# One key stack without zeros, read as 64-row tiles, in a two-layer cross-attention kernel on eight Trainium2 cores

## Chip, cores and metric

The kernel runs on the 8 cores of one Trainium2 chip, one batch element on each core; the cores exchange nothing. The metric is the device time in microseconds of the slowest core, as the median of several runs.

## What is computed

Per core, x is 512 tokens x 256 features and ctx is 64 tokens x 256. Layer 0 is cross-attention to ctx and an FFN; layer 1 is causal self-attention with rotary embedding, cross-attention to ctx and an FFN. All attention has 16 heads of 16. Cut to what matters here:

```python
def layer0(x, ctx):                      # no layer norm
    x = x + attn(x @ Wq + bq, ctx @ Wk + bk, ctx @ Wv + bv) @ Wo + bo
    return x + gelu(x @ W1 + b1) @ W2 + b2

def layer1(x, ctx):
    h = ln(x)
    q, k, v = rope(h @ sa_wq + sa_bq), rope(h @ sa_wk + sa_bk), h @ sa_wv + sa_bv
    x = x + attn(q, k, v, causal=True) @ sa_wo + sa_bo            # the self-attention
    q, k, v = rope(ln(x) @ ca_wq + ca_bq), rope(ctx @ ca_wk + ca_bk), ctx @ ca_wv + ca_bv
    x = x + attn(q, k, v) @ ca_wo + ca_bo
    return x + gelu(ln(x) @ fc1_w + fc1_b) @ fc2_w + fc2_b
```

## The kernel before, in words

The 512 tokens are four tiles of 128, worked on as two halves of 256. Matmuls run in fp32r; what needs more precision is split into a high part (a rounded copy, by ScalarE) and a low part (the rest, by VectorE or GpSimd), and three products are summed (high x high, high x low, low x high): weights in "wsplit", activations in "turn" and "hid".

For attention the split is folded into the contraction. A head has four slots of 16 rows (SLOTS, HR = 64 rows in all): for queries high, low, high and a shift row, for keys high, high, low and a one. Two heads make 128 rows, a pair. "hi" and "lo" write the slots in token-major form, and "qflip" and "kflip" transpose them (TensorE, L947) and copy a bank of four pairs to `qstack` and `kstack`. In the self-attention a query matmul must see one head only. Before the change this is done with zeros: `kstack` exists twice, `kstack0` holds the even heads in rows 0 to 63 and zeros below, `kstack1` the odd heads in rows 64 to 127 and zeros above. "clear_keys" (L1532, GpSimd) writes all zeros once, when the memory, which layer 0 uses for its weights and its context, is free: after "rows" of layer 0, "cflip" and "cvals" of layer 2, and "mask". Each "kflip" then copies two halves of 64 rows (L1169 on ScalarE, L1427 on VectorE), and each matmul with keys is 128 rows deep.

The self-attention of a half goes by four groups g of four heads. "peak" (TensorE) multiplies queries with keys, with the queries stationary, into a bank, adds the causal mask by a bf16 matmul of an identity with `mask` (last matmul of each bank), and VectorE reduces the bank to the negative maximum (L1444). "shift" transposes the maxima, ScalarE copies them, and the SP queue writes them by DMA into the shift row of `qstack` ("maxrow"). "score" (or "dscore", for banks on the diagonal) multiplies keys (stationary) with queries; ScalarE takes exp of the whole bank (L1185); on the diagonal GpSimd zeroes what is masked (L1624). "weigh" multiplies the values with the exps in four column tiles of 32, and "weighed" copies the result out. In layers 0 and 2 the context attention does the same with "cpeak", "cscore" and "cweigh" (tiles of 64 x 32), whose stack `kctx` keeps its zeros in both versions.

Which matmuls share a PSUM bank is written in SCORE_BANKS and PEAK_BANKS, one list per half, with entries (head of the group, key or query tile, first column, columns): before, half 0 has three banks per group for either kind (two of two heads x 256 columns, one of four heads x 128), half 1 has eight peak banks (one head each, 384 or 512 columns) and seven score banks.

No order is written by hand. The class Plan lays down steps with their dependencies and buffers (lay_down, attention, self_scores, ffn), and order_steps plays them through with assumed costs (KINDS, OTHERS, QUERIES_ONLY): at each moment an engine takes the startable step with the longest way to the end plus a favour for half 0 and a hand-set LEAN. MOVED says which steps run on another engine than usual. The result is a fixed program per engine, and each engine waits only by semaphores. Buffers (8 banks, 6 probs, 4 hid, and so on) are assigned in the same play. All input DMAs, "wload" among them, and "maxrow" are issued by SP in that order.

Of the kernel before, what the change touches and what calls it, by code (L numbers as in the profile page):

```python
# [10 lines left out]

# [3 lines left out]
F32 = mybir.dt.float32  # L15
# [6 lines left out]
P = 128  # L22
# [35 lines left out]
    [[(0, 1, 0, 256), (1, 1, 256, 256)], [(2, 1, 0, 256), (3, 1, 256, 256)],  # L58
     [(j, 0, 128 * j, 128) for j in range(4)]],
# [33 lines left out]
    "clear_keys": [("pool", 3.5)], "mask": [("dve", 0.5)],  # L93
# [17 lines left out]
    "kflip": [("pe", 0.45), ("act", 0.48), ("dve", 0.6)],  # L111
# [20 lines left out]

OTHERS = {
    ("qflip", "dve"): [("pe", 0.46), ("dve", 0.6)],
    ("kflip", "act"): [("pe", 0.43), ("act", 0.96)], ("kflip", "dve"): [("pe", 0.43), ("dve", 1.2)],
# [13 lines left out]
    ("base", 0, 1): "dve", ("base", 2, 0): "dve", ("clear_kctx", 0): "pool", ("clear_kctx", 2): "pool",  # L149
    ("clear_max",): "pool", ("clear_vals", 1): "pool", ("clear_vals", 2): "pool", ("fbase", 0, 1): "dve",  # L150
    ("fbase", 2, 0): "dve", ("hid", 0, 0, 0): "dve", ("hid", 0, 0, 1): "dve", ("hid", 0, 0, 2): "dve",
    ("hid", 0, 0, 4): "dve", ("hid", 0, 0, 5): "dve", ("hid", 0, 0, 6): "dve", ("hid", 0, 0, 7): "dve",
    ("hid", 0, 1, 0): "dve", ("hid", 0, 1, 1): "dve", ("hid", 0, 1, 2): "dve", ("hid", 0, 1, 3): "dve",
    ("hid", 0, 1, 4): "dve", ("hid", 0, 1, 5): "dve", ("hid", 0, 1, 6): "dve", ("hid", 0, 1, 7): "dve",
    ("hid", 2, 0, 0): "dve", ("hid", 2, 0, 1): "dve", ("hid", 2, 0, 2): "dve", ("hid", 2, 0, 4): "dve",
    ("hid", 2, 0, 6): "dve", ("hid", 2, 0, 7): "dve", ("hid", 2, 1, 0): "dve", ("hid", 2, 1, 1): "dve",
    ("hid", 2, 1, 2): "dve", ("hid", 2, 1, 3): "dve", ("hid", 2, 1, 4): "dve", ("hid", 2, 1, 5): "dve",
    ("hid", 2, 1, 6): "dve", ("kflip", 1, 0, 0, 0): "dve", ("kflip", 1, 0, 1, 0): "act",
    ("kflip", 1, 0, 1, 1): "act", ("kflip", 1, 1, 0, 0): "act", ("kflip", 1, 1, 0, 1): "act",
    ("kflip", 1, 1, 1, 0): "act", ("kflip", 1, 1, 1, 1): "act", ("lo", 0, 0, 0): "pool", ("lo", 0, 0, 1): "pool",  # L160
    ("lo", 0, 1, 0): "pool", ("lo", 0, 1, 1): "pool", ("lo", 2, 0, 0): "pool", ("lo", 2, 0, 1): "pool",
    ("qflip", 0, 0, 1, 0): "dve", ("qflip", 0, 1, 0, 1): "dve", ("qflip", 0, 1, 1, 0): "dve",
    ("qflip", 0, 1, 1, 1): "dve", ("qflip", 1, 0, 1, 1): "dve", ("qflip", 1, 1, 0, 0): "dve",
    ("qflip", 1, 1, 0, 1): "dve", ("qflip", 1, 1, 1, 0): "dve", ("qflip", 1, 1, 1, 1): "dve",
    ("qflip", 2, 0, 1, 1): "dve", ("qflip", 2, 1, 0, 1): "dve", ("rope", 2, 0, 0): "pool", ("rope", 2, 0, 1): "pool",
    ("rope", 2, 1, 1): "pool", ("ropeadd", 1, 0, 0): "pool", ("ropeadd", 1, 0, 1): "pool",
    ("ropeadd", 1, 1, 1): "pool", ("sine", 1, 1, 1): "dve", ("sine", 2, 0, 0): "dve", ("sine", 2, 1, 0): "dve",
    ("up", 2, 0, 3): "act", ("up", 2, 1, 0): "act", ("up", 2, 1, 3): "act", ("up", 2, 1, 5): "act",
    ("wsplit", "cq1", 0): "dve", ("wsplit", "w10", 1): "dve", ("wsplit", "w10", 2): "dve",
    ("wsplit", "w20", 0): "dve", ("wsplit", "w20", 1): "dve", ("wsplit", "w20", 2): "dve",  # L170
    ("wsplit", "w20", 3): "dve", ("wsplit", "w21", 0): "dve", ("wsplit", "w21", 1): "dve",
    ("wsplit", "w21", 3): "dve", ("wsplit", "wo0", 0): "dve", ("wsplit", "wq0", 0): "dve",
    ("wsplit", "wq1", 0): "dve",
}

HOP = {"act": 0.2, "dve": 0.18, "pe": 0.26, "pool": 0.17, "sp": 0.15, "dma": 0.0, "lat": 0.0, None: 0.2}
OWN_HOP = 0.07
START = 0.65
SWITCH = 3.0
FAVOUR = 5.73  # L180

LEAN = {
    ("cflip", (2,)): -50, ("clear_kctx", (0,)): -10, ("clear_keys", (1,)): 20, ("const", "ck0"): 150,
    ("const", "ck1"): -15, ("const", "cols"): 5, ("const", "ctx"): 100, ("const", "ctx_cos"): -3,
    ("const", "ctx_rows"): 50, ("const", "cv0"): 20, ("const", "cv1"): -100, ("const", "ident"): 250,
    ("const", "rope_cos"): -20, ("const", "row_q0"): 200, ("const", "rows_late"): -150, ("cscore", (0, 0)): -10,
    ("cscore", (0, 1)): -13, ("cscore", (2, 0)): 14, ("csplit", (2,)): -10, ("cvals", (2,)): 100,
# [11 lines left out]
TABLE_LOAD = 1.4  # L199
TABLE = {"cscore": "exp", "dscore": "exp", "score": "exp", "up": "gelu"}  # L200


def parts_of(step):

    if step[0] in QUERIES_ONLY and step[1] != 1:
# [53 lines left out]
class Plan:  # L259
# [18 lines left out]
    def lay_down(self):  # L278
# [41 lines left out]
        for p in range(2):  # L320
            add(("clear_keys", p), early)
# [120 lines left out]
    def order_steps(self):  # L442
# [7 lines left out]
        def way_through(s, part):  # L450
            return sum(price(s, n) + HOP[e] for n, (e, _) in enumerate(parts_of(s)) if n >= part)

# [1232 lines left out]
```

## Time and profile before

| | us |
|---|---|
| median of 3 runs (slowest core) | 212.05 |
| lowest and highest run | 210.19, 212.19 |
| profiled execution: span of core 5 | 207.9 |
| spans of the 8 cores | 207.1, 207.1, 206.9, 203.9, 206.8, 207.9, 207.7, 207.5 |
| TensorE busy on the profiled core | 183.3 (88%) |
| VectorE, ScalarE, GpSimd busy | 151.6, 114.2, 72.3 |

The profile gives the time of its own execution as spans alone, from a core's first to its last instruction; the runs' times also hold what lies around the span. A row of a timeline is: start, duration, engine, line, operation, tiles (written <- read), count, and in brackets the idle time before it with what ended it. Matmuls overlap in the pipeline, so the distance between starts tells their price, not the duration. PE is TensorE's matmul, PEld its weight load, DVE VectorE, ACT ScalarE, POOL GpSimd. The profile names the two operands of a matmul as moving, stationary or the other way round; `bank<-kstack,qstack` are the peaks, `bank<-qstack,kstack` the scores, `bank<-mask,ident_bf` the masks, `bank<-probs,vself` is "weigh".

### The profile page before, as it was taken

The numbers are of one execution on the slowest core, as the hardware profiler recorded it, in microseconds if no ns is written. First come the engines' busy times: TensorE is split into PE (matmuls) and PEld (weight loads), VectorE is DVE, ScalarE is ACT, GpSimd is POOL, SyncE is SP. The second block draws the span as 40 slices with busy tenths as digits, with TensorE's granted clock in tenths as the row PEclk, the third lists the DMA queues.
The fourth block names the chain that finished last, engine by engine and source line by source line (L and its number), as shares of the span: only waits on it lengthen the run. The fifth ranks groups of instructions, "written<-read, shape, count | busy, mean of one in ns | idle before, by whom it ended". The sixth has DMA issues, their size and how long they took to land. (4 is left out here: it accounts for less than half of the span.)

```text
span 207.7 us, 4151 instructions; the slowest of 8 cores (203.9 to 207.9 us)
## 1 busy us (share of the span) xinstructions
PE 183.3 (88%) x1572; PEld 158.6 (76%) x1574; DVE 151.6 (73%) x330; ACT 114.2 (55%) x238; POOL 72.3 (35%) x94
## 2 busy tenths in 40 slices
PE   0298999999769996999979999999987999899992
PEld 0187997699669995999948576576676797799992
DVE  0338998778774889997997998815698785677541
ACT  2237668864202615574779944797454846734440
POOL 8015402182923046563363521234471301051000
PEclk9999999999988999699999999999999999999999
DMA  6998716443000000302102000000000000000101
GB/s 116 193 302 240 213 51 190 118 116 90 0 0 0 3 0 2 100 6 52 51 3 73 29 4 1 5 1 0 3 2 0 3 0 3 0 0 3 51 0 51
DMA packets 9426, 10.78 MB, mean 52 GB/s; under 512 B 1376, under 2 KB 8000, under 8 KB 9408
## 3 DMA queue, kind: packets, MB, share of 16 engines
q1 hardware_dynamic: 9408, 10.53, 18.6%
q8 instruction: 12, 0.20, 0.4%
q14 instruction: 6, 0.05, 0.1%
HBM read 9.97 MB, written 0.52 MB: 51 GB/s over the span
## 5 line engine op out<-in xcount | busy, mean ns | idle before, releaser
L1185 ACT ACTIVATE probs<-bank 128x512 f32<-128x512 f32 x56 | 29.7, 601 | 10.1 <-PE bank L814 10.0
L1213 ACT ACTIVATE gelu<-bank,cols 128x256 f32<-128x256 f32 x32 | 15.0, 475 | 27.3 <-PE bank L814 27.1
L1444 DVE TENSOR_REDUCE neg_max<-bank 128x1 f32<-128x384 f32 (+3 forms) x44 | 25.1, 630 | 1.8 <-PE bank L814 1.8
L814 PE MATMUL bank<-down_w_hi,hid_hi 128*128 128x256 f32 x64 | 19.3, 302 | 3.2 <-DVE hid_lo L1479 3.2
L1473 DVE CAST hid_hi<-gelu 128x256 fp32r<-128x256 f32 x28 | 15.0, 536 | 9.7 <-ACT gelu L1213 9.7
L1624 POOL TENSOR_SCALAR_AFFINE_SELECT probs<-probs 128x256 f32<-128x256 f32 (+1 forms) x24 | 12.6, 529 | 22.0 <-ACT probs L1185 21.4
L814 PE MATMUL bank<-down_w_lo,hid_hi 128*128 128x256 f32 x64 | 18.9, 295 | 0.0
L814 PE MATMUL bank<-down_w_hi,hid_lo 128*128 128x256 f32 x64 | 18.7, 293 | 0.0
L814 PE MATMUL bank<-turned_hi,up_w_hi 128*128 128x256 f32 x64 | 18.3, 286 | 0.1
L814 PE MATMUL bank<-turned_hi,up_w_lo 128*128 128x256 f32 x64 | 17.9, 280 | 0.0
L814 PE MATMUL bank<-turned_lo,up_w_hi 128*128 128x256 f32 x64 | 17.9, 280 | 0.0
L814 PE MATMUL bank<-kstack,qstack 128*128 128x256 f32 (+3 forms) x64 | 17.3, 375 | 0.1
L1479 DVE TENSOR_TENSOR hid_lo<-gelu,hid_hi 128x256 fp32r<-128x256 f32 x28 | 14.0, 499 | 2.4 <-ACT hid_hi L1213 1.5
L814 PEld LDWEIGHTS bank<-down_w_hi,hid_hi 128*128 128x128 f32 x64 | 13.1, 204 | 3.4 <-DVE hid_lo L1479 3.4
L814 PE MATMUL bank<-qstack,kstack 128*128 128x256 f32 (+1 forms) x96 | 14.9, 291 | 0.0
L947 PE MATMUL bank<-ident,split 128*128 128x128 f32 x96 | 14.2, 287 | 0.2 <-POOL split L1589 0.2
L814 PEld LDWEIGHTS bank<-qstack,kstack 128*128 128x128 f32 x96 | 12.3, 190 | 2.5 <-issue 1.4
L1152 ACT ACTIVATE split<-raw 128x512 fp32r<-128x512 f32 x12 | 7.5, 629 | 12.2 <-DVE raw L1359 6.5
L1497 POOL TENSOR_TENSOR sine<-raw,rope_sin 128x512 f32<-128x512 f32 (+1 forms) x5 | 5.9, 1181 | 20.6 <-DVE raw L1359 20.6
L814 PEld LDWEIGHTS bank<-down_w_hi,hid_lo 128*128 128x128 f32 x64 | 13.0, 204 | 0.0
L814 PEld LDWEIGHTS bank<-down_w_lo,hid_hi 128*128 128x128 f32 x64 | 13.0, 203 | 0.0
L1336 DVE TENSOR_TENSOR turned_lo<-bank,turned_hi 128x256 fp32r<-128x256 f32 x20 | 7.9, 419 | 6.7 <-ACT turned_hi L1135 6.4
(169 smaller groups left out, 534.5 us busy)
## 6 DMA issues: line engine op xcount, KB each, us to landing
stage<-in_w SPq DMA_DIRECT2D x16, 256.0 KB, 3.1
rows_bc<-in_rows SPq DMA_DIRECT2D x1, 896.0 KB, 7.8
stream<-in_x SPq DMA_DIRECT2D x2, 256.0 KB, 5.2
stage<-in_wq SPq DMA_DIRECT2D x2, 256.0 KB, 4.3
ctx_ck<-in_ck SPq DMA_DIRECT2D x2, 256.0 KB, 6.2
ctx_rows<-in_ctx_rows SPq DMA_DIRECT2D x1, 512.0 KB, 8.0
stage<-in_wo SPq DMA_DIRECT2D x2, 256.0 KB, 6.0
ctx_cv<-in_cv SPq DMA_DIRECT2D x2, 256.0 KB, 6.8
```

The lines of the kernel that those rows point to most:

```text
L814: return nc.tensor.matmul(out, stationary, moving, start=start, stop=stop, **kw)
L947: last = nc.tensor.transpose(out[:, n * P:(n + 1) * P], src[:, at:at + 2, :, :].rearrange("p h s e -> p (h s e)"), ident[:])
L1152: last = nc.scalar.activation(split_of(l, h, i)[:, :, 0:3:2, :].bitcast(F32R), twice(raw_of(step)[:, 0:D]), ACT.Copy)
L1185: last = nc.scalar.activation(probs[u][:], src[:], ACT.Exp, scale=SCALE)
L1213: last = nc.scalar.activation(into[:], src[:, 0:TH], ACT.Gelu_apprx_tanh, bias=col("b11" if l else "b10", c))
L1336: last = nc.vector.tensor_tensor(turned[h][1][:, :, at], src[:, 0:D].rearrange("p (k n) -> p k n", k=KT), turned[h][0][:, :, at].bitcast(F ...
L1444: last = nc.vector.tensor_reduce(neg_max[h][:, i, j:j + n], src[:, 0:n * width].rearrange("p (a k) -> p a k", a=n), AX.X, ALU.max, negate= ...
L1473: last = nc.vector.tensor_copy(hid[u][0][:], gelu[u][:])
L1479: last = nc.vector.tensor_tensor(hid[u][1][:], gelu[u][:], hid[u][0][:].bitcast(F32), ALU.subtract)
L1497: return nc.gpsimd.tensor_tensor(two(out), two(raw_)[:, :, ::-1, :], sin.unsqueeze(1).to_broadcast([raw_.shape[0], raw_.shape[-1] // HD, 2 ...
L1624: last = nc.gpsimd.affine_select(out=t, in_=t, compare_op=ALU.is_ge, fill=0.0, base=0, pattern=[[0, len(entries)], [1, P]], channel_multip ...
```

## The change

- `kstack` is one tile of 128 rows: even heads in rows 0 to 63, odd heads in rows 64 to 127, no zeros. "clear_keys" and its memsets are gone; "kflip" copies a bank as a whole on one engine and waits itself for what "clear_keys" waited for. A tile `spare` keeps the memory layout.
- Matmuls of peaks and scores read 64 rows of both stacks, with tile position (0, 0) or (64, 0). The mask matmul stays as it is.
- A bank holds heads of one row half only (heads p and p + 2), so the next bank has the other half. Half 0 has four banks per group for either kind (two of 2 x 256 and two of 2 x 128 columns), half 1 has eight peak banks as before and eight score banks (six of 2 x 256, two of 2 x 128). "exp" and the zeroing read the columns used.
- The order is found anew: other costs in order_steps (per-shape TensorE times, what an engine adds at the end of a step and on the way to another, a price for VectorE and GpSimd on their shared port), another MOVED, another LEAN (some 190 entries for 70), FAVOUR 33.06 for 5.73.

```diff
 SCORE_BANKS = [
-    [[(0, 0, 0, 256), (1, 0, 256, 256)], [(2, 0, 0, 256), (3, 0, 256, 256)],
-     [(j, 1, 128 * j, 128) for j in range(4)]],
-    [[(2 * m, k, 0, 256), (2 * m + 1, k, 256, 256)] for k in range(3) for m in range(2)]
-    + [[(j, 3, 128 * j, 128) for j in range(4)]],
+    [[(p, k, 0, 256 - 128 * k), (p + 2, k, 256 - 128 * k, 256 - 128 * k)] for k in range(2) for p in range(2)],
+    [[(p, k, 0, 256 if k < 3 else 128), (p + 2, k, 256 if k < 3 else 128, 256 if k < 3 else 128)]
+     for k in range(4) for p in range(2)],
 ]
 PEAK_BANKS = [
-    [[(0, 1, 0, 256), (1, 1, 256, 256)], [(2, 1, 0, 256), (3, 1, 256, 256)],
-     [(j, 0, 128 * j, 128) for j in range(4)]],
+    [[(p, i, 0, 128 * (i + 1)), (p + 2, i, 128 * (i + 1), 128 * (i + 1))] for i in (1, 0) for p in range(2)],
     [[(j, i, 0, 384 + 128 * i)] for i in range(2) for j in range(4)],
 ]
...
-        kstack = [sb(f"kstack{p}", [P, PAIRS, T], F32R) for p in range(2)]
+        kstack = sb("kstack", [P, PAIRS, T], F32R)
+        sb("spare", [P, PAIRS, T])
...
+        def head_rows(j):
+            return slice(HR * (j % 2), HR * (j % 2 + 1))
...
-                        mm(out[:, at:at + n_keys], qstack[h][:, t, i * P:(i + 1) * P],
-                           kstack[j % 2][:, t, 0:n_keys], n == 0, False)
+                        mm(out[:, at:at + n_keys], qstack[h][head_rows(j), t, i * P:(i + 1) * P],
+                           kstack[head_rows(j), t, 0:n_keys], n == 0, False, (HR * (j % 2), 0))
...
-                        last = mm(out[:, at:at + n_q], kstack[j % 2][:, t, k * P:(k + 1) * P],
-                                  qstack[h][:, t, TH - n_q:TH], n == 0, n == len(entries) - 1)
+                        last = mm(out[:, at:at + n_q], kstack[head_rows(j), t, k * P:(k + 1) * P],
+                                  qstack[h][head_rows(j), t, TH - n_q:TH], n == 0, n == len(entries) - 1,
+                                  (HR * (j % 2), 0))
...
-                    for p in range(2) if last_engine(step) == "act" else range(1):
-                        act.wait_ge(*end_of("pool", ("clear_keys", p)))
-                        rows_ = slice(HR * p, HR * (p + 1))
-                        last = nc.scalar.activation(kstack[p][rows_, 4 * g:4 * g + 4, n * P:(n + 1) * P],
-                                                    src[rows_, :].rearrange("p (a n) -> p a n", a=4), ACT.Copy)
+                    for end in ends_under_kstack():
+                        act.wait_ge(*end)
+                    last = nc.scalar.activation(kstack[:, 4 * g:4 * g + 4, n * P:(n + 1) * P],
+                                                src[:].rearrange("p (a n) -> p a n", a=4), ACT.Copy)
...
-                elif kind == "clear_keys":
-                    p = step[1]
...
-                    last = nc.gpsimd.memset(kstack[p][:].bitcast(F32), 0.0)
```

## Rows read from the trace of the kernel before

**Rows 1.** Spans of the cores and the clock granted to each.

```profile
core 5: 207.9 us, clock 0.982
```

**Rows 2.** The chain that ended last, core 5: start, us, what.

```profile
113.65 0.60 ACT kstack L1169
...
114.30 4.67 PE bank L814 x38
```

**Rows 3.** Busy time by stretch: PE, PEld, DVE, ACT, POOL, granted clock, DMA share, GB/s.

```profile
60.30:63.80 3.50, 3.50 (x19) 3.50 (x19) 1.13 (x3) 0.47 (x1) 0.00 (x0) 0.51 0.00 0
...
114.00:147.00 33.00, 32.95 (x328) 22.39 (x320) 23.52 (x50) 23.74 (x53) 11.62 (x21) 1.00 0.03 10
```

**Rows 4.** Timeline of TensorE: four of its waits, in brackets.

```profile
59.44 0.39 PE L814 MATMUL bank<-down_w_hi,hid_hi 128*128 128x256 f32 x1 [3.21 <-DVE hid_lo L1479]
...
83.84 1.63 PE L947 MATMUL bank<-ident,key_split 128*128 128x128 f32 x8 [2.30 <-DVE key_split L1415]
...
106.00 1.25 PE L947 MATMUL bank<-ident,key_split 128*128 128x128 f32 x8 [1.37 <-DVE key_split L1415]
...
151.75 0.38 PE L814 MATMUL bank<-wo_hi,turned_hi 128*128 128x256 f32 x1 [0.56 <-DVE turned_lo L1336]
```

**Rows 5.** Timeline of GpSimd and VectorE around the memset.

```profile
51.81 6.97 POOL L1532 MEMSET kstack<- 128x4096 f32 x2 [0.28 <-DVE stream L1466]
...
53.95 4.97 DVE L1473 CAST hid_hi<-gelu 128x256 fp32r<-128x256 f32 x1 [1.48 <-ACT gelu L1213]
59.30 0.29 DVE L1473 CAST hid_hi<-gelu 128x256 fp32r<-128x256 f32 x1
```

**Rows 6.** kstack's copies (ns min/median/max, first and last start); qstack's group.

```profile
L1169 ACT ACTIVATE kstack<-bank x13: 571/592/597, 86.1 to 113.7; 64x512 fp32r<-64x512 f32 x13
L1427 DVE CAST kstack<-bank x3: 674/694/695, 86.4 to 88.6; 64x512 fp32r<-64x512 f32 x3
...
L1161 ACT ACTIVATE qstack<-bank 128x512 fp32r<-128x512 f32 x13 | 7.5, 592 | 6.0 <-PE bank L947 6.0
```

**Rows 7.** Timeline of TensorE: a 64-row group behind 128-row ones; transposes in stream.

```profile
44.72 0.60 PE L909 MATMUL bank<-ident,heads_out 128*128 128x128 f32 x4
45.25 0.71 PE L870 MATMUL bank<-ident,key_split 64*128 64x64 f32 x8
...
109.90 1.04 PE L947 MATMUL bank<-ident,split 128*128 128x128 f32 x8
110.77 1.04 PE L947 MATMUL bank<-ident,key_split 128*128 128x128 f32 x8
```

**Rows 8.** Timeline of TensorE: peaks, mask, weigh and scores of half 1.

```profile
115.62 0.23 PE L814 MATMUL bank<-mask,ident_bf 128*128 128x128 bf16 x1
115.66 0.47 PE L814 MATMUL bank<-kstack,qstack 128*128 128x512 f32 x1
115.98 0.23 PE L814 MATMUL bank<-mask,ident_bf 128*128 128x128 bf16 x1
116.14 0.89 PE L814 MATMUL bank<-probs,vself 128*32 128x256 f32 x16
...
132.08 0.64 PE L814 MATMUL bank<-probs,vself 128*32 128x256 f32 x8
132.65 0.96 PE L814 MATMUL bank<-qstack,kstack 128*128 128x256 f32 x6
133.55 0.43 PE L814 MATMUL bank<-probs,vself 128*32 128x128 f32 x8
```

**Rows 9.** Timeline of TensorE: the peaks of one group of half 0.

```profile
91.63 0.48 PE L814 MATMUL bank<-kstack,qstack 128*128 128x256 f32 x2
...
91.99 0.64 PE L814 MATMUL bank<-kstack,qstack 128*128 128x128 f32 x4
92.47 0.39 PE L814 MATMUL bank<-mask,ident_bf 128*128 128x512 bf16 x1
```

**Rows 10.** Groups by shape: busy us, mean ns of one, idle before.

```profile
L1185 ACT ACTIVATE probs<-bank 128x512 f32<-128x512 f32 x56 | 29.7, 602 | 10.1 <-PE bank L814 10.0
```

More of the change, by code:

```diff
@@ L318, in lay_down @@
                          deps=[("wload", w, j), ("const", "cols"), ("const", "rows_late")])
-        early = [("rows", 0, h, i) for h in range(HALVES) for i in range(TPH)] + [("cflip", 2), ("cvals", 2)]
-        for p in range(2):
-            add(("clear_keys", p), early)
         for l in range(3):
@@ L369, in attention @@
                     k = ("kflip", 1, h, i, g)
-                    bank(k, *[e for e, _ in parts_of(k)[1:]], deps=[("lo", *s), ("clear_keys", 0), ("clear_keys", 1)])
+                    early = [("rows", 0, hh, t) for hh in range(HALVES) for t in range(TPH)] + [("cflip", 2), ("cvals", 2)]
+                    bank(k, last_engine(k), deps=[("lo", *s)] + early)
         if l == 1:
@@ L493, in hop, with port_wait @@
         def hop(e, to):
-            return 0.0 if "lat" in (e, to) else OWN_HOP if e == to else HOP[to]
+            return 0.0 if "lat" in (e, to) else TAIL[e] + HOP[to]
+        def port_wait(e, s):
+            other = "pool" if e == "dve" and s[0] in SHARED else "dve" if e == "pool" else None
+            return max(0.0, held[other] - now) if other else 0.0
         def after(time, what, *about):
@@ L503, in ended @@
                 after(time, "free")
-                after(time + HOP[None], "end", e, s)
+                after(time + TAIL[e] + HOP[None], "end", e, s)
             if part + 1 < len(parts_of(s)):
@@ L511, in ended @@
                 return
-            after(time + HOP[None], "end", None, s)
+            after(time + TAIL[e] + HOP[None], "end", None, s)
             for u in users[s]:
@@ L679, in latest, with ends_under_kstack @@
             return most.values()
-        def kflip_ends(h, t, g):
-            return [end_of(e, ("kflip", 1, h, t, g)) for e, _ in parts_of(("kflip", 1, h, t, g))[1:]]
+        def head_rows(j):
+            return slice(HR * (j % 2), HR * (j % 2 + 1))
+        def ends_under_kstack():
+            ends = [end_of("dve", ("rows", 0, h, i)) for h in range(HALVES) for i in range(TPH)]
+            ends += [end_of("dve", ("cflip", 2)), end_of("act", ("cflip", 2)), end_of("dve", ("cvals", 2)),
+                     end_of("dve", ("mask",))]
+            return latest(*ends)
         def readers_before(pool, step):
@@ L963, in _ @@
                     queries = [last_end(("qflip", 1, h, t, g // 2)) for t in range(TPH)]
-                    keys = [end for hh in range(h + 1) for t in range(TPH) for end in kflip_ends(hh, t, g // 2)]
+                    keys = [last_end(("kflip", 1, hh, t, g // 2)) for hh in range(h + 1) for t in range(TPH)]
                     for end in latest(*queries, *keys):
@@ L1184, in _ @@
                     u = unit("probs", step)
-                    last = nc.scalar.activation(probs[u][:], src[:], ACT.Exp, scale=SCALE)
+                    width = sum(columns_of(step)) if kind != "cscore" else 512
+                    last = nc.scalar.activation(probs[u][:, 0:width], src[:, 0:width], ACT.Exp, scale=SCALE)
                 elif kind == "cweigh":
@@ L1423, in _ @@
                     n = tokens_of(h, t)
-                    for p in range(1 if ("act", step) in plan.position else 0, 2):
-                        dve.wait_ge(*end_of("pool", ("clear_keys", p)))
-                        rows_ = slice(HR * p, HR * (p + 1))
-                        last = nc.vector.tensor_copy(kstack[p][rows_, 4 * g:4 * g + 4, n * P:(n + 1) * P],
-                                                     src[rows_, :].rearrange("p (a n) -> p a n", a=4))
+                    for end in ends_under_kstack():
+                        dve.wait_ge(*end)
+                    last = nc.vector.tensor_copy(kstack[:, 4 * g:4 * g + 4, n * P:(n + 1) * P],
+                                                 src[:].rearrange("p (a n) -> p a n", a=4))
                 elif kind == "values":
```

161 lines of the change are left out of this document (104 added, 57 removed), and 13 rows, old and new, of tables (LEAN, MOVED).

## The prediction, made without seeing the result

> **What bounds the kernel now.** I read the spans of all cores first: seven of eight are within 1.1 us of each other, so one core may stand for all, and I follow core 5, the longest [rows 1]. The runs' median, 212.05 us, is 4.15 us above that span; this I take as constant and add at the end. The chain of work that ended last [rows 2] then shows where time is made: from 114.30 on it stays on TensorE, up to 146 us, and again from 180 to 204.5. The table of stretches [rows 3] says the same: TensorE is busy in 32.95 of the 33 us from 114 to 147, while VectorE has 23.5 and ScalarE 23.7. So what counts is TensorE's own time: the time that its instructions take, and the time in which it stands or is granted half of its clock. The latter, from 12 us on: it waits 3.21 us for hid_lo, 2.30 and 1.37 us ahead of transposes, 2.3 us in seven waits between 147 and 160 (0.56 the longest) [rows 4], 0.18 and 0.69 us in two later ones. Behind the two longest, the granted clock is 0.51 over 3.5 us with TensorE busy all along (from 60.3 [rows 3], and likewise from 84.2): the level of 1.2 GHz, at which half of 3.4 us is lost, 1.7 us each. Together 10.0 + 3.4 = 13.4 us can be won back; all the rest is instructions, a first wait for loads and a tail.
>
> **The zeros.** GpSimd's two memsets of kstack run 6.97 us from 51.81. VectorE's cast of hid_hi, started at 53.95, takes 4.97 us and ends as the memset ends; the same cast takes 0.29 us elsewhere [rows 5]. TensorE's 3.21 us wait is for the hid_lo behind it, and the slow clock follows it. Without the memsets this pair goes: 3.2 + 1.7 = 4.9 us. What is late next there is ScalarE's GELU, which itself waits for TensorE, so TensorE runs on. Bounds: 0 (something else stops it) and 4.9; I take 4.9. The new waits of kflip (rows of layer 0, cflip and cvals of layer 2, mask) are what the memset waited for, over by 51.8 us, while the first kstack copy is at 86.1: nothing.
>
> **The copies.** Sixteen half copies (13 of 592 ns on ScalarE, 3 of 694 ns on VectorE) [rows 6] become eight whole ones, four on each; a whole one costs as a half one does, since qstack's 128x512 copies take 592 ns [rows 6]. ScalarE is spared (13 - 4) x 0.59 = 5.3 us, VectorE pays one copy, 0.7 us. This lies beside TensorE except ahead of 114.30 [rows 2], where kstack copies end the chain; I count it with the gaps below.
>
> **The peaks.** Each bank of peaks is key matmuls and then one mask matmul. With 64-row tiles the keys have another array shape than the mask, which stays 128 rows deep. What does a change of shape cost? [rows 7]: four 128-row transposes start at 44.72, the 64-row group follows at 45.25; eight such transposes take 0.87 us from 109.90 on, 0.109 each, so the step from the last one is 0.53 - 3 x 0.109 = 0.20 us, 0.09 more than in stream. For the shape of 32 columns it is the same: a run of six score matmuls between two such groups takes 0.90 us [rows 8] where six in stream take 6 x 0.118 = 0.71. From a mask to the next keys it is 0.04 us in one shape, but 0.16 to the 32-column shape [rows 8]. So entering the keys costs 0.12 us, and leaving them 0.09: 0.21 us per bank. Half 1 has 32 banks, before and after: 32 x 0.21 = 6.7 us. Half 0: before, per group, 0.36 + 0.36 + 0.52 = 1.24 us (from 91.63 to 91.99, and 0.48 to the mask with 0.04 behind it [rows 9]); now four banks, two of 0.36 + 0.26 (the mask of 256 columns streams 0.05 longer, uncovered) and two of about 0.30 + 0.26: 2.36 us, 1.12 more, times 4 = 4.5 us. Peaks: +11.2 us; bounds 0 (no stall between these two shapes) and 15 (48 banks at 0.31, with the weight load behind each stall uncovered for 0.1 as well). I take 11.2, as the three steps between 64 and 128 rows that the trace has in stream all show the stall.
> The Trainium skill, "TensorEngine Tiling (Array Packing)", Tiling Modes, Key Properties, states it for every matmul, not only for transposes: to change the tiling mode drains the array. The trace agrees where it can, 0.20 us instead of 0.11. By the rule the peaks cost the 11.2 us of the sum; without it, nothing.
>
> **The scores.** 96 matmuls with zero rows stand in 15 runs between 99.9 and 145.5 us. By the order of before, a run that starts behind 128-row work or ends at such work (also the mask) pays a stall; a run that goes on into peaks saves one: net 8 x 0.19 = 1.5 us. Against it, score banks b and b+1 now sit in different row halves and different PSUM banks. Do such matmuls run beside each other? For column tiles the trace says yes: eight of 256 columns take 0.57 us with their stall, 0.07 each [rows 8]. For row tiles alone there is no row; bounds 0 and one 0.118 us per matmul pair. Where two banks are adjacent, the last of one goes beside the first of the next: 48 banks less 15 runs = 33 times 0.115 = 3.8 us, which I take. The number of exps goes from 44 to 48, but 16 of them are half as wide: ScalarE pays at most 4 x 0.60 = 2.4 us [rows 10], and the reduces of half 0 and the selects go by more and narrower banks as well; all of it lies beside TensorE.
>
> **The order.** Every step can move, and "up" steps with a second GELU on ScalarE go from 4 to 13, which takes a cast of 0.29 to 0.54 us off VectorE; FFN stretches are bound by TensorE already, so nothing. What an order can win is the waiting left: 2.30 + 1.7 + 1.37 + 2.3 + 0.18 + 0.69 = 8.5 us. The wait at 106.00 is behind VectorE, which gains slack as TensorE gets slower there; the one at 83.84 stands behind a long key_split [rows 4] that runs beside GpSimd, and the new costs count that neighbour; between 147 and 180 few other steps exist to fill in. I take 60%, 5.1 us; bounds 0 and 8.5.
>
> **Sum.** 207.9 - 4.9 + 11.2 + 1.5 - 3.8 - 5.1 = 206.8 us span; + 4.15 = 211.0 us, 0.5% below before. Two large numbers cancel, and that is the forecast: no change that can be told (a measurement of this kernel tells about 1%).
>
> **Rivals.** *No stall* between 64-row keys and the mask: -12.7 us, so 198.3; the 1.4 us wait at 106 is then not absorbed: about 200. For it: the trace has no matmul with a 64-row tile at a given position, only transposes. Against it: rows 7.
> *Slower: the row tiles do not meet.* The score banks are emptied by one exp each, 0.60 us [rows 10], while TensorE fills a pair in four times 0.118 us or less; once banks are scarce they come one at a time, other shapes step between the halves of a pair, and the gain turns into stalls. Price: the 3.8 us lost, and nine more runs x 0.19 = 1.7: 216.5 us. It decides once TensorE's added time exceeds what gaps give back by 2.1 us. The same number stands for the case that pairs are adjacent and still run one after the other. For it: in cweigh, tiles of both row halves already alternate and the time is explained by columns alone. Against: runs of 12 matmuls exist.
> The Trainium skill, "TensorE: Matmul & The Clock Gate", Part 3, says that small-K matmuls in distinct row groups run concurrently with starts some 4 ns apart. By it alone every pair would fold up, which is my 3.8 us or, with heads alternating inside a pair too, more; no row of this trace has it for rows alone.
> *The clock falls in the peaks.* TensorE's streaming share of a 512-column bank falls from 0.27 of 0.36 us to 0.27 of 0.57. Each stretch of half clock as in [rows 3] costs 1.7 us; three of them, 216.1. Against: here it fell only behind waits of over 2 us.
>
> **Chances.** Forecast 0.45 (its own range 207 to 215), no stall 0.17, tiles do not meet 0.22, clock 0.08, else 0.08. Faster by over 1% (below 209.9): 0.17 + 0.17 + 0.04 = 0.38. Slower by over 1% (above 214.2): 0.08 + 0.18 + 0.08 + 0.02 = 0.36. Within 1%: 0.26. Range: 201 leaves out half of the first rival, 217.5 the worst of the others.
>
> **What would show it.** Mask to next keys at 0.16 instead of 0.04 us and keys to mask 0.07 longer, 0.57 instead of 0.36 us per 512-column bank (wrong: 0.36); starts of score matmuls of neighbouring banks a few ns apart (wrong: 0.118 everywhere); no cast over 2 us on VectorE near 54 us and granted clock 1.00 there; TensorE's waits from 12 us on at about 3.4 us in sum. A chain that lies on VectorE or ScalarE through the peaks would make the whole argument wrong.

## The result, and the profile after

The changed kernel takes 232.6 us (median of 4 runs, 230.2 to 234.7), the kernel before 211.3 us on the same chip: ratio 1.097, 95% interval 1.088 to 1.106. It is slower by 10%, outside the range of the prediction and on the other side of its "no change". The profiled execution took 232.23 us; its longest core has a span of 230.2 us, the mean of the eight is 227.7 (before: 206.9). In some executions the cores of one die show a lower clock than the others and take some per cent longer (227.7 us of mask64, one of its six; 224.2 of nomask, one of four; 231.3 of halfmask, one of six; two of the four of deep_peaks), and no reading below rests on these.

The spans and clocks of the cores (two of the eight), against [rows 1]:

```profile
core 3: 229.7 us, clock 0.874
...
core 7: 230.2 us, clock 0.874
```

The clock is the news: 0.874 where it was 0.982. As it has two levels (full and half), the time at the lower one is 2 x (1 - clock) x span: 57.9 us on core 3, and 54.9 us in the mean of the eight cores, against 5.8 before (mean clock 0.986). Where it lies is seen in the page's slices of core 3 (each 5.74 us):

```profile
PEclk9999999999999985596796555555999999999999
```

and in the stretches of core 3 (columns as in [rows 3]):

```profile
52.00:66.00 14.00, 14.00 (x116) 13.74 (x115) 9.67 (x30) 5.35 (x15) 1.47 (x3) 1.00 0.06 20
80.00:100.00 20.00, 20.00 (x98) 14.91 (x97) 12.38 (x27) 7.31 (x17) 7.82 (x9) 0.66 0.09 28
100.00:122.00 22.00, 22.00 (x153) 15.34 (x153) 14.24 (x28) 11.20 (x25) 12.01 (x17) 0.84 0.16 49
122.00:160.00 38.00, 38.00 (x172) 19.73 (x174) 18.58 (x34) 10.89 (x25) 4.40 (x9) 0.51 0.01 1
...
150.60:160.00 9.40, 9.40 (x71) 5.58 (x72) 2.01 (x4) 3.42 (x8) 0.81 (x2) 0.51 0.01 3
```

Around 60 us, where the clock had fallen before [rows 3], it is 1.00. The peaks stand from 81.4 to 150.6 us; from 85 to 160 us the clock is down for most of the time, on all eight cores, while TensorE is shown busy nearly throughout (all of the 80 us on core 3, 79.6 on core 5): this is no fall behind a wait. VectorE is busy in 49 to 65% of these stretches and ScalarE in 29 to 51%, so TensorE still bounds. On core 3 the clock is at half in three stretches, 84.7 to 98.4, 105.2 to 112.0 and 122.3 to 159.8 us. The last one goes on for 9 us after the last mask, through "weigh", scores and plain 128-row matmuls.

How the fall begins, in TensorE's timeline of core 3 (half 0, start and us):

```profile
81.42 0.50 PE L899 MATMUL bank<-kstack,qstack 64*128 64x256 f32 x2
81.86 0.28 PE L899 MATMUL bank<-mask,ident_bf 128*128 128x256 bf16 x1
82.07 0.50 PE L899 MATMUL bank<-kstack,qstack 64*128 64x256 f32 x2
...
84.52 0.58 PE L899 MATMUL bank<-kstack,qstack 64*128 64x256 f32 x2
85.03 0.40 PE L899 MATMUL bank<-mask,ident_bf 128*128 128x256 bf16 x1
...
90.63 0.69 PE L899 MATMUL bank<-kstack,qstack 64*128 64x128 f32 x2
91.25 0.39 PE L899 MATMUL bank<-mask,ident_bf 128*128 128x256 bf16 x1
91.57 0.69 PE L899 MATMUL bank<-kstack,qstack 64*128 64x128 f32 x2
```

and a bank of half 1 at either level:

```profile
120.09 0.23 PE L899 MATMUL bank<-mask,ident_bf 128*128 128x128 bf16 x1
120.25 0.44 PE L899 MATMUL bank<-kstack,qstack 64*128 64x384 f32 x1
120.62 0.23 PE L899 MATMUL bank<-mask,ident_bf 128*128 128x128 bf16 x1
120.78 0.44 PE L899 MATMUL bank<-kstack,qstack 64*128 64x384 f32 x1
...
140.47 0.69 PE L899 MATMUL bank<-kstack,qstack 64*128 64x384 f32 x1
141.09 0.29 PE L899 MATMUL bank<-mask,ident_bf 128*128 128x128 bf16 x1
141.31 0.68 PE L899 MATMUL bank<-kstack,qstack 64*128 64x384 f32 x1
```

At full clock the mask leads to the next keys after 0.16 us (120.62 to 120.78; 0.04 in [rows 8]), the keys to the mask after 0.37: the change of shape costs what was forecast, and so in half 0, where the bank from 81.42 to 82.07 takes 0.65 us, forecast 0.62. But 140.47 to 141.31 is 0.84 instead of 0.53, and 32 of the 48 banks of core 3 lie in its stretches of half clock.

The other parts of the change did what was said. VectorE's timeline has no long cast, against the 4.97 us of [rows 5]:

```profile
54.71 0.29 DVE L1558 CAST hid_hi<-gelu 128x256 fp32r<-128x256 f32 x1 [1.30 <-ACT gelu L1299]
...
55.41 0.29 DVE L1558 CAST hid_hi<-gelu 128x256 fp32r<-128x256 f32 x1
```

The copies of kstack are eight, each at the time of a half one in [rows 6]:

```profile
L1254 ACT ACTIVATE kstack<-bank x4: 595/598/635, 74.9 to 116.0; 128x512 fp32r<-128x512 f32 x4
L1512 DVE CAST kstack<-bank x4: 681/692/692, 79.6 to 115.5; 128x512 fp32r<-128x512 f32 x4
```

And eight score matmuls of 256 columns take 0.67 us up to "weigh" (162.78 to 163.45), where [rows 8] has six in 0.90, and in stream eight would be 0.94:

```profile
162.78 0.74 PE L899 MATMUL bank<-qstack,kstack 64*128 64x256 f32 x8
163.45 0.42 PE L899 MATMUL bank<-probs,vself 128*32 128x256 f32 x4
```

TensorE's waits from 12 us on add up to 5.8 us on core 3, before 10.0 [rows 4] on core 5; I had said 3.4.

### The profile page after: what moved, and what is told of

The parts are those of the page before. It is cut to its first block, busy times and chain, and to the rows that moved or that the text cites. A ratio compares the mean times of both kernels' runs of the same rounds, so it can differ in the third digit from the quotient of the medians.

```text
span 230.2 us, 4172 instructions; the slowest of 8 cores (225.2 to 230.2 us)
## 1 busy us (share of the span) xinstructions
PE 213.2 (93%) x1578; PEld 168.1 (73%) x1578; DVE 133.2 (58%) x309; ACT 113.9 (49%) x251; POOL 77.5 (34%) x112
## 4 chain that ended last, share of the span: by engine, by line
PE 73%; DVE 11%; issue 5%; ACT 4%; DMA 3%; POOL 2%; SPq 1%; POOLq 0%; DVEq 0%
PE bank L899 59%; PE bank L1032 6%; DVE neg_max L1523 3%; DMA ctx_in<-in_ctx 3%; PE bank L994 3%; ACT probs L1271 2%; PE bank L1144 2%; PE bank L1078 2%; SPq L656 1%; DVE wo_lo L1383 1%; DVE stats L1402 1%; DVE key_split L1501 1%; DVE stream L1570 1%; POOL raw L1658 1%; DVE raw L1445 1%
## 5 line engine op out<-in xcount | busy, mean ns | idle before, releaser
L1271 ACT ACTIVATE probs<-bank 128x512 f32<-128x512 f32 (+1 forms) x64 | 30.6, 554 | 21.3 <-PE bank L899 21.1
L1529 DVE TENSOR_REDUCE neg_max<-bank 128x1 f32<-128x512 f32 (+3 forms) x48 | 27.8, 598 | 11.1 <-PE bank L899 10.9
L899 PE MATMUL bank<-kstack,qstack 64*128 64x256 f32 (+3 forms) x64 | 30.8, 526 | 0.0
L1700 POOL TENSOR_SCALAR_AFFINE_SELECT probs<-probs 128x256 f32<-128x256 f32 x32 | 13.4, 438 | 48.4 <-ACT probs L1271 47.9
L899 PEld LDWEIGHTS bank<-kstack,qstack 64*128 64x128 f32 x64 | 14.6, 251 | 8.7 <-issue 4.8
L899 PE MATMUL bank<-probs,vself 128*32 128x256 f32 (+1 forms) x192 | 15.6, 422 | 0.4 <-ACT probs L1271 0.4
L899 PEld LDWEIGHTS bank<-qstack,kstack 64*128 64x128 f32 x96 | 10.4, 240 | 5.8 <-issue 4.9
L899 PE MATMUL bank<-qstack,kstack 64*128 64x256 f32 (+1 forms) x96 | 14.3, 367 | 0.0
L899 PE MATMUL bank<-mask,ident_bf 128*128 128x128 bf16 (+1 forms) x48 | 14.2, 295 | 0.0
L1032 PEld LDWEIGHTS bank<-ident,split 128*128 128x128 f32 x96 | 11.9, 152 | 1.1 <-DVE split L1498 0.6
```

The lines of the kernel that those rows point to most:

```text
L899: return nc.tensor.matmul(out, stationary, moving, start=start, stop=stop, **kw)
L1032: last = nc.tensor.transpose(out[:, n * P:(n + 1) * P], src[:, at:at + 2, :, :].rearrange("p h s e -> p (h s e)"), ident[:])
L1271: last = nc.scalar.activation(probs[u][:, 0:width], src[:, 0:width], ACT.Exp, scale=SCALE)
L1529: last = nc.vector.tensor_reduce(neg_max[h][:, i, j:j + 2 * n - 1:2], src[:, 0:n * width].rearrange("p (a k) -> p a k", a=n), AX.X, ALU.ma ...
L1700: last = nc.gpsimd.affine_select(out=t, in_=t, compare_op=ALU.is_ge, fill=0.0, base=0, pattern=[[0, len(entries)], [1, P]], channel_multip ...
```

## The experiments

Theory after the result: *64-row keys that alternate with a 128-row mask bring the granted clock down, and this costs some 20 us beside the changes of shape themselves*. Rivals: the 64-row tiles as such; the new order; the changes' own time, bigger than I took it. In the table "half" is the mean over the cores of 2 x (1 - clock) x span in the profiled execution, "span" the mean span, both worked out from the rows of the cores. The kernel before was run on the same chip each time (210.1 to 212.1 us); ratios with their intervals.

| run | us | ratio to before | span | half |
|---|---|---|---|---|
| changed kernel | 232.6 | 1.097 [1.088, 1.106] | 227.7 | 54.9 |
| deep | 200.7 | 0.955 [0.949, 0.961] | 197.7 | 3.2 |
| mask64 | 206.5 | 0.976 [0.968, 0.984] | 198.9 | 9.7 |
| nomask | 206.2 | 0.976 [0.969, 0.984] | 199.4 | 15.4 |
| deep_mask64 | 217.6 (214.6 to 220.2) | - | 209.9 | 10.1 |
| zeros_new | 207.7 | 0.984 [0.978, 0.991] | 203.8 | 4.1 |
| deep_peaks | 202.4, 203.1 | - | 197.8 | 3.2 |
| before_nozero | 206.1 | 0.977 [0.970, 0.985] | 202.4 | 3.1 |
| before_mask64 | 224.7 | 1.064 [1.057, 1.070] | 220.5 | 18.1 |
| mask4 | 223.7 | 1.066 [1.059, 1.072] | 217.5 | 2.7 |
| mask2 | 238.1 | 1.125 [1.111, 1.139] | 230.4 | 50.9 |
| halfmask | 208.9 | - | 202.5 | 14.0 |
| keys2 | 251.9 | 1.193 [1.180, 1.205] | 245.9 | 72.2 |
| keys2_mask64 | 207.5 | 0.981 [0.971, 0.990] | 201.5 | 7.5 |
| before_nomask | 208.8 | 0.984 [0.978, 0.990] | 204.2 | 8.1 |
| zeros_nomask | 207.6 | 0.985 [0.980, 0.991] | 203.0 | 9.4 |
| zeros_pieces | 207.7 | 0.980 [0.967, 0.992] | 202.2 | 3.8 |

The column "us" has the median of all executions, but for deep_peaks, where both usable values stand. A "-" stands where no ratio was formed.

**One shape throughout.** All keys read over 128 rows (both heads of a pair are then summed in one result), in peaks and scores:

```
-  mm(..., qstack[h][head_rows(j), t, ...], kstack[head_rows(j), t, 0:n_keys], n == 0, False, (HR * (j % 2), 0))
+  mm(..., qstack[h][:, t, ...], kstack[:, t, 0:n_keys], n == 0, False)
```

> The changed kernel in its own order, with key matmuls of peaks and scores 128 rows deep again at no tile position (two heads are summed, so the separation of heads is left out, and the self-attention's exps are taken at a twentieth of the scale to stay finite). Theory S (changes of array shape take 0.2 us per bank of peaks and leave the array so idle that its clock falls): no such change is left in the peaks, clock above 0.97, time 201 to 206 us, mask to next keys 0.04 us. Rival R (64-row matmuls leave half of the rows idle and the clock falls by that): the same, 201 to 206 us. Rival O (the new order is what costs): 225 us or more, clock below 0.9.

200.7 us: the order, the banks, the copies and the missing zeros are together worth 4.5% of the time before. All of the loss, 32 us (30 by the ratios, as the chips differ a little), comes in with the 64-row reading. The opposite repair gives the mask its keys' shape (it then reaches the queries in that half of the rows; a maximum taken over more keys is still an upper bound for the softmax):

```
-  ident_bf[:], mask[:, 0:n, :], False, True)
+  ident_bf[head_rows(j), :], mask[head_rows(j), 0:n, :], False, True, (HR * (j % 2), 0))
```

> The changed kernel with the mask matmul 64 rows deep in the row half of its keys, so that it has the keys' array shape (the mask then reaches only 64 of the 128 queries of a bank, and the maxima of the others run over masked keys too). Theory S: no shape change inside the peaks, clock above 0.97, 200 to 206 us. Rival R: the drains go, about 10 us, but the clock stays below 0.9 and the time at 215 to 222 us. Rival O: 225 us or more.

The other one takes the mask matmul out of the peaks:

```
-  last = mm(out[...], ident_bf[:], mask[:, 0:n, :], False, True)
```

> The changed kernel without the 48 mask matmuls of the peaks (maxima run over masked keys too). Theory S: like the run with the 64-row mask, and 1 to 4 us less where peaks of the two row halves now run beside each other: 197 to 205 us, clock above 0.97. Rival R: clock below 0.9 still, 212 to 222 us. Rival O: 225 us or more.

Either takes 26 us off the changed kernel, with all its 64-row keys still there: 64-row keys as such do not cost them. But two things went at once, for without a 128-row mask between them, keys of the two row halves also run beside each other. On core 3 of mask64, 16 pairs of key matmuls start within 0.02 us of each other, and 20 of nomask, but none in the changed kernel.

A clock above 0.97 was expected of both; nomask has 0.962 in the mean. On core 3, TensorE waits 1.08 us (mask64) and 1.41 us (nomask) for VectorE's maxima, and a stretch at half clock follows. A longer one, of 10 and 14 us, begins during or just behind sixteen matmuls of one column each (`bank<-cols,stage`), where TensorE is shown busy. In deep the clock stays at 1.00 there. The changed kernel's second stretch, 105.2 to 112.0, begins at the same matmuls (104.80), so that up to 7 of its 55 us of half clock may not belong to the masks.

**Changes of shape under 128-row keys.** deep with a 64-row mask (rows 0 to 63):

```
-  ident_bf[:], mask[:, 0:n, :], False, True)
+  ident_bf[0:HR, :], mask[0:HR, 0:n, :], False, True, (0, 0))
```

> As the run with 128-row keys, but with the mask matmul 64 rows deep: every bank of peaks changes the array shape twice, as in the changed kernel, while the keys fill all rows (heads not separated, exps at a twentieth of the scale, mask on 64 of 128 queries). Theory S: 0.2 us per bank and the clock falls as in the changed kernel: 225 to 233 us, clock below 0.92. Rival R: the drains alone, 209 to 214 us, clock above 0.97.

Here there are as many changes, but most of the work is 128 rows deep. Neither range was met: the theory asked for 225 us or more with a clock below 0.92, the rival for 209 to 214. The two lower executions, 214.6 and 216.0 us, are 15 us over deep, and the mean span is 12 us over. Core 5 ran at clock 1.000 with 206.5 us, 7.5 us over deep's core 5 (199.0, at 0.991) and 11.4 over deep's core 3 (195.1, at 1.000): at full clock the changes cost about the 10.1 us of 48 x 0.21. On six of the eight cores the clock is at half for one stretch of 10 to 14 us, like the first one of the changed kernel, and stays up after it. Its core 3:

```profile
80.00:100.00 20.00, 20.00 (x97) 15.31 (x97) 11.71 (x27) 6.42 (x16) 8.18 (x10) 0.66 0.11 27
...
122.00:160.00 38.00, 37.20 (x323) 25.80 (x320) 23.05 (x55) 22.25 (x52) 11.63 (x25) 1.00 0.00 1
```

From 80 to 100 us the clock is 0.66, as in the changed kernel, so changes of shape can bring it down there with 128-row keys too. The long stretch from 122 to 160 us, 0.51 in the changed kernel, is at 1.00 here: that one needs the 64-row keys. The same edit in the kernel before:

> The kernel before with nothing changed but the mask matmul of the peaks, 64 rows deep at position (0, 0) (it reaches 64 of 128 queries; maxima of the others run over masked keys too): two changes of shape in each of 44 banks, keys 128 rows. By 0.21 us per bank: 9.2 us, 218 to 221 us, mask to next keys 0.16 us, keys to mask some 0.07 longer, clock hardly changed (above 0.95). Rival (with changes of shape alone the clock falls as in the changed kernel): 228 us or more, clock below 0.9. Rival (no stall with 128-row keys): 210 us.

14 us for 44 banks, where 9.2 were worked out; 12.3 us more half clock come with it, and at the 0.40 us lost for each that is found below they make up the rest. So some fall needs neither the new order nor 64-row keys, but it is far smaller without them.

**The other terms alone.** The new order and banks with the old zeroed stacks (memsets on GpSimd, half copies, 128-row reading):

> New order and new banks with the old stacks: two kstacks, zeros written by GpSimd in the order's first gap behind layer 0's rows, kflip as two half copies, matmuls 128 rows deep. The same results as the reference. If the order is worth its own (the run with 128-row keys and no zeros had 200.7 us against 210.1 of before), putting the zeros back costs the memset's stall, up to 4.9 us, and a few half copies: 202 to 208 us, clock above 0.96. Rival (what was won there came from the zeros that went, the order is worth nothing): 209 to 212 us.

The kernel before without the zeros (both heads in one stack read over 128 rows, the memsets one column of a spare tile):

```
-  last = nc.gpsimd.memset(kstack[p][:].bitcast(F32), 0.0)
+  last = nc.gpsimd.memset(spare[:, p, 0:1], 0.0)
```

> The kernel before in its own order, without the two 3.5 us memsets (one-column memsets of another tile stand for them) and with one key stack read 128 rows deep (heads not separated, exps at a twentieth of the scale); the half copies stay. By the prediction's step the stall of VectorE's cast, TensorE's 3.2 us wait and one stretch of half clock go: 4.9 us, ratio 0.977 (205.2 us at 210.1). Rival (something else is late there, or the clock falls anyway): ratio 0.99 to 1.00.

Order and banks give 3.1 us, no zeros 4.6 us against the same chip's time of before: the 4.9 of the prediction, nearly. With the zeros gone on both sides, from before_nozero to deep, the new order, banks and whole copies give 4.7 us (mean spans 202.4 and 197.7). 128-row keys in the peaks alone, 64-row score tiles kept:

> The changed kernel with 128-row keys in the peaks only (their maxima mix two heads, exps at a twentieth of the scale); the scores stay in 64-row tiles. Peaks and mask have one shape. Theory S (what costs is the change of shape around each mask): 198 to 203 us, near the run with 128-row keys everywhere: paired scores save some 5 us of TensorE, some 19 borders of score runs cost 0.19 us each. Rival R (64-row matmuls by themselves pull the clock down): 205 us or more, clock below 0.96.

The two executions are 2 us over deep, which ran on another chip; the mean spans are the same (197.8 and 197.7). Paired score tiles save TensorE time (above), but no gain of the kernel can be told.

**Is it the clock?** If so, more work of the right kind must make the kernel faster. Each bank's mask is issued four times, and the number of changes stays:

```
-  last = mm(out[...], ident_bf[:], mask[:, 0:n, :], False, True)
+  for copy in range(4):
+      last = mm(out[...], ident_bf[:], mask[:, 0:n, :], False, copy == 3)
```

> The changed kernel with the mask matmul of every peaks' bank issued four times in a row (it adds its minus 1e30 four times instead of once, which leaves every maximum as it is). The number of changes between 64-row keys and the 128-row mask stays two a bank. A further mask matmul of 128 columns costs about 0.053 us at full clock, so three more in each of 48 banks are 7.7 us of TensorE. Theory A (each change of shape costs its 0.21 us and nothing else, and the half clock is a by-product of how much TensorE does): the time rises by 7.7 us or more, 240 us and over. Theory B (the clock falls where 64-row keys alternate with the mask, with 64-row work being the larger part; more 128-row work between them lets it stay up): the half-clock stretches of 58 us a core shrink and the time rises by less than 5 us or falls, 215 to 236 us. If all 58 us stay at half clock, 16 us are added: 245 us or more.

With 144 matmuls more it is 9 us faster, 223.7 against 232.6. Clocks of two cores, and banks of half 0 and half 1 on core 3:

```profile
core 2: 215.5 us, clock 1.000
core 3: 220.0 us, clock 0.990
```

```profile
86.80 0.50 PE L899 MATMUL bank<-kstack,qstack 64*128 64x256 f32 x2
87.23 0.61 PE L899 MATMUL bank<-mask,ident_bf 128*128 128x256 bf16 x4
87.77 0.50 PE L899 MATMUL bank<-kstack,qstack 64*128 64x256 f32 x2
...
119.99 0.44 PE L899 MATMUL bank<-kstack,qstack 64*128 64x384 f32 x1
120.37 0.40 PE L899 MATMUL bank<-mask,ident_bf 128*128 128x128 bf16 x4
120.69 0.44 PE L899 MATMUL bank<-kstack,qstack 64*128 64x384 f32 x1
```

The keys are left after 0.38 us and the mask after 0.32; one mask took 0.16, so three more cost 0.16 to 0.17 (half 1), and twice that at 256 columns. The added work is 32 x 0.17 + 16 x 0.32 = 10.6 us, more than the 7.7 expected, as the masks of half 0 have 256 columns. Taken off the mean span, 217.5 - 10.6 = 206.9 us: an estimate of what the changed kernel would take with its clock up. That is the mean span of the kernel before, so by this estimate the change would have won nothing even at full clock. Its 227.7 us are 20.8 us more, and they go with 54.9 - 2.7 = 52.2 us of half clock: 0.40 us lost for each us of it.

> The changed kernel with the mask matmul issued twice in every peaks' bank. Added work at full clock 48 x 0.053 = 2.5 us. Dose between the changed kernel (232.6 us, 58 us of half clock a core) and the one with four (223.7 us, 0 to 7 us). If the clock comes up in proportion to the added work, 58 x 2/3 = 39 us of half clock and 229 us; if it is a matter of one step, either about 235 us with it all there or 218 us with it gone.

The dose is no straight line: with one more mask a bank the half clock stays at 50.9 us, and 238.1 us is the answer for "it is all still there". The core with the least of it (clock 0.953) has a span of 220.2, the one with the most (0.869) of 235.9.

> The changed kernel with the mask matmul only in every second bank of the peaks (the maxima of the other banks then take in the positions of a query's future; nothing else is left out). 24 banks change shape instead of 48. Runs so far: 48 banks 232.6 us with 58 us of half clock a core, none 206.2 us with 10 to 20 us of it. Theory A (each change costs a fixed time): halfway, 219 us, with the half clock near 35 us. Theory B (the clock falls only where nearly all of TensorE's work in a stretch is cut up by changes): nearer to none, 208 to 214 us, half clock under 25 us. Theory C (few changes are enough to bring the clock down): nearer to all, 224 to 232 us.

With half of the changes (the mask in odd banks only) nearly all of the loss is gone, 208.9 us. This does not show that the changes have to stand densely, for the keys of an even bank and of the odd one behind it now have no mask between them. On core 3:

```profile
81.82 0.51 PE L899 MATMUL bank<-kstack,qstack 64*128 64x256 f32 x4
82.26 0.28 PE L899 MATMUL bank<-mask,ident_bf 128*128 128x256 bf16 x1
```

Four matmuls of 256 columns, of two banks, are left after 0.44 us, as long as the two of one bank take in the changed kernel (81.42 to 81.86): they run in pairs. So the run halves the changes and also ends the 64-row keys that run alone.

**Which kind of work?** The 64-row keys doubled, the mask once:

```
+  for copy in range(2):
       for n, (j, i, at, n_keys) in enumerate(entries):
-          mm(..., n == 0, False, (HR * (j % 2), 0))
+          mm(..., n == 0, copy == 0 and n == len(entries) - 1, (HR * (j % 2), 0))
```

> The changed kernel with the 64-row key matmuls of every peaks' bank issued twice (the second set begins the bank anew, so the values stay). Two changes of shape a bank, as before; the work added is 64 rows deep: half 1 16 x 0.16 + 16 x 0.22 = 6.1 us, half 0 about 2.6 us, in all 8.7 us of TensorE at full clock. Adding three 128-row masks a bank brought the clock up and took 9 us off. Theory A (what counts is how much of the stretch TensorE stands in changes of shape; any work between them holds the clock): clock over 0.97 on most cores and 222 to 228 us. Theory B (64-row keys are what brings it down, and only 128-row work holds it): half clock stays at 50 us a core or more, and 8.7 us and what half clock adds to it come on top: 241 to 252 us.

> The run with doubled 64-row keys (251.9 us, 50 to 80 us of half clock a core), with its mask matmul over 64 rows in its keys' half as well: the peaks then hold 64-row work only, dense, and no change of shape. It tells whether 64-row keys bring the clock down by themselves or only together with the changes. The run with single keys and a 64-row mask took 206.5 us with 3 to 14 us of half clock; 8.7 us of work come on top. Theory A (both are needed): the clock stays over 0.95 and the time is 206.5 + 8.7, less the waits for VectorE that the added work fills: 209 to 216 us. Theory B (64-row work by itself is enough when there is much of it): half clock over 30 us a core and 225 to 240 us.

251.9 us: 19 us more for 8.7 us of work, with 72.2 us of half clock. The same added keys with the mask in their own shape: 207.5 us. Between these two kernels stands only the shape of 48 mask matmuls, and 44 us. (The 207.5 us are below the 209 to 216 expected.) The clock rows of the latter, and how it fills TensorE in half 1:

```profile
core 6: 206.6 us, clock 0.959
core 7: 199.1 us, clock 1.000
```

```profile
121.96 0.74 PE L899 MATMUL bank<-kstack,qstack 64*128 64x512 f32 x4
122.54 0.24 PE L899 MATMUL bank<-mask,ident_bf 64*128 64x128 bf16 x2
122.58 0.72 PE L899 MATMUL bank<-kstack,qstack 64*128 64x512 f32 x4
123.14 0.24 PE L899 MATMUL bank<-mask,ident_bf 64*128 64x128 bf16 x2
```

Four key matmuls of 512 columns take 0.58 us to the mask, 0.14 each, where one by itself is followed after 0.32 with 128 rows [rows 8]: banks of the two row halves run beside each other. That is why the doubled keys cost only 1 us there. With a 128-row mask between, nothing pairs (in keys2, none of the 128 key matmuls of core 3) and each bank pays for its change.

**Controls and candidates.** Without the mask in the kernel before, in zeros_new, and zeros_new with its memsets in eight pieces each:

> The kernel before with its mask matmuls in the peaks taken out and nothing else changed. Control for the run of the changed kernel without them: if leaving the mask out were worth as much there as here, the 26 us between the changed kernel and that run would not be the changes of shape. Theory (the 26 us are the changes of shape and the clock they cost): here only the 48 x 0.053 = 2.5 us of the matmuls themselves go, 207 to 209 us. Rival (the mask costs by its presence, by its place in the stream and not by its rows): 200 us or less.

> The new order and banks with the two stacks and their zeros of the kernel before, all keys read over 128 rows, and no mask matmul in the peaks (the reduction takes the banks' own columns as they are, as in the run of the changed kernel without mask matmuls). It tells whether taking the mask out is worth something by itself: it takes 48 x 0.053 = 2.5 us off TensorE's peaks. Theory A (TensorE bounds the peaks): 207.7 - 2.5 = 205 us. Rival (VectorE's 1.4 us reductions bound them, and TensorE then waits and may lose its clock): 207 to 210 us, no gain.

> The run of the new order with the two zeroed stacks (207.7 us), with the two memsets on GpSimd cut into eight pieces each (512 columns). That run is valid and 3 us faster than before; its memsets hold VectorE's casts as in the kernel before. Theory (a cast gets in between two pieces; what is lost is the hold by one long instruction): no cast over 1.2 us there, and the 3 to 5 us that the zeros cost come back: 203 to 205 us. Rival (VectorE is held as long as GpSimd has memsets in its queue): casts stay near 4 us, 207 to 209 us.

The mask's own time is small in both 128-row kernels: 2 us on before's chip in one, nothing in the other. The pieces gave no clear gain, 207.7 us as with two long memsets: on core 3 the casts are at most 0.70 us long, and its span is 199.5 us, but on core 0 one still takes 3.52 us, and its span is 205.0. Of the kernels with the whole output, mask64 and nomask are the fastest, 2.4% under the kernel before and 11% under the changed one.

## Why the prediction was wrong

**The zeros: right.** 4.9 us forecast; taken out of the kernel before alone, they gave 4.6 us. After the change the clock is 1.00 at that place (52 to 66 us).

**The copies, and VectorE and ScalarE: right.** Eight whole copies at a half one's time; both engines have slack through the peaks of the changed kernel.

**The change of shape: right at full clock.** 0.21 us a bank and 11.2 us in all were forecast. The rows after show 0.16 us from mask to keys and banks of 0.65 and 0.53 us, and deep_mask64 has 7.5 to 11.4 us for 48 banks. The Trainium skill, "TensorEngine Tiling (Array Packing)", Tiling Modes, Key Properties, says that changing the mode drains the array; the rows agree, for matmuls as for transposes.

**The scores: right in direction, wrong in mechanism.** I let only the last matmul of one bank meet the first of the next. The trace has four matmuls of two banks, queued one bank behind the other, as two pairs: starts at 161.555 and 161.562, then 161.777 and 161.783. As the two of one bank share a row half and start 0.22 us apart, the first of the second bank must have been taken ahead of the second of the first. The Trainium skill, "TensorE: Matmul & The Clock Gate", Part 3, says that small-K matmuls in distinct row groups run together, with starts some 4 ns apart; they do here, at 6 to 7 ns. So *the row tiles do not meet* is refuted. Eight matmuls of 256 columns take 0.67 us instead of 0.94, with the change of shape to "weigh" in it. It brought the kernel nothing that can be told: deep, without such tiles, and deep_peaks, with them, have the same mean span. The reason was not looked for.

**The order: a little less.** With the copies' halves and zeros kept, order and banks give 3.1 us, and 4.7 us without the zeros and with whole copies; forecast were 5.1, and 5.8 us of waits remain instead of 3.4.

**The sum at full clock: near, a little low.** It was 206.8 us for the longest core, 1.1 us below before. mask4, which has the changes of shape and its clock up, comes to 220.0 - 10.6 = 209.4 us for its longest core and to 206.9 in the mean, where before has 207.9 and 206.9. So the sum was low by 1 to 3 us. The gains of order and scores were smaller than forecast, which goes the same way. How much of the rest is luck is open, as no run prices each term alone in this order.

**The clock: here it failed.** I had the mechanism, as the rival *the clock falls in the peaks*, and gave it three stretches of 1.7 us, 5.1 us in all, and a chance of 0.08, with the argument that "here it fell only behind waits of over 2 us". In the sum it stood at nothing. The runs show 54.9 us of half clock per core and 20.8 us lost. On core 3 there are three stretches, but of 13.7, 6.8 and 37.5 us, not of 3.5 as in [rows 3]. The argument was about the past of a kernel that never had the pattern: [rows 8] have one change of shape for every six to sixteen matmuls, not two for every one or two key matmuls, so the absence of a fall there said nothing. The size was wrong for a second reason: I priced single short stretches, while the clock stays down through most of the pattern and 9 us past its end, and all work between and behind the banks (from 122 to 160 us above all) runs at half clock with it.

What is shown: the fall comes with a 128-row mask between the 64-row keys (mask64, keys2_mask64 and nomask have the 64-row keys without it and keep 0.96 or more in the mean), grows with 64-row work in it (keys2), is weaker where the larger part is 128 rows deep (deep_mask64, before_mask64), and goes with enough 128-row work in between (mask4) or with the mask in every second bank (halfmask).

What stays open: whether the changes of shape do it, or that they keep the 64-row keys from running in pairs, so that half of the rows stand empty. In mask64, nomask, halfmask and keys2_mask64 the keys pair, in the changed kernel, mask2, mask4 and keys2 they do not (core 3 of each), and so both readings fit all of these. That changes alone have a part is seen in deep_mask64 and before_mask64, which have no 64-row keys: 10.1 and 18.1 us of half clock where deep and before have 3.2 and 5.8. A kernel with the heads of one row half only, and the mask in their shape, would have 64-row keys alone without a change of shape; it was not run.

## What to carry to other kernels

When an edit makes two shapes of tile alternate on TensorE, put the short one into the other's shape before anything else: here one call, that of the mask, is worth 26 us. Price such an edit at both levels of the clock, for the whole stretch in which the pattern stands and some us behind it, and take no comfort from a trace that never shows the pattern. And check a suspected clock loss by adding work: if the kernel gets faster with more of it and the granted clock goes up, as in mask4, the clock was what it lost by.

## What was not expected of the hardware

- 144 more matmuls in 48 banks made the kernel 9 us faster (mask4).
- The clock stayed at half for 9 us after the last mask (0.51 from 150.6 to 160 us on core 3), with TensorE shown busy.
- Matmuls of different row halves pair across banks and out of their queued order, 6 to 7 ns apart; four of 512 columns then take 0.58 us, and 8.7 us of doubled keys cost the kernel 1 us (keys2_mask64), or 19 us with another shape between (keys2).
- A half-clock stretch costs less than half of itself, 0.40 us for each us: a bank of peaks takes 0.84 us instead of 0.53, not twice as long.
